# Where the rotation tables and the first weights stand in the order of DMA requests

## The edit

In SyncE's loop over the 32 x tiles, the table of group j was requested right after the second x tile of group j. Now the table of group j-1 is requested there, and the last table after the loop. The waits that belong to a table (for the rotation two groups earlier, which frees its buffer) are as before, for the table's own number. On GpSimd's queue the first value weights now wait for the first x tile to land, and the first key weights for the second.

```diff
--- before.py
+++ after.py
@@ -220,11 +220,9 @@
                 e.wait_ge(S["nrm"], i - 3)
             e.dma_start(out=xb[i % 4][:], in_=x[gr * 512 + (i % 4) * 128:gr * 512 + (i % 4 + 1) * 128, :]
                         ).then_inc(S["xl%d" % (i % 4)], 16)
-            if i % 4 == 1:
-                if j >= 2:
-                    e.wait_ge(S["ro"], 2 * (j - 1))
-                e.dma_start(out=tab[j % 2][:], in_=tabs[gr * 128:(gr + 1) * 128, :]
-                            ).then_inc(S["tb%d" % (j % 2)], 16)
+            if i % 4 == 1 and i >= 5:
+                table(e, j - 1)
+        table(e, 7)
         for n in range(STEPS):
             for k, (gr, behind) in enumerate(reload):
                 if WHEN[behind] == n:
@@ -279,6 +277,12 @@
         e.wait_ge(S["so"], 16 * 8)
         e.wait_ge(S["xst"], 16 * 8)
 
+    def table(e, j):
+        if j >= 2:
+            e.wait_ge(S["ro"], 2 * (j - 1))
+        e.dma_start(out=tab[j % 2][:], in_=tabs[ORDER[j] * 128:(ORDER[j] + 1) * 128, :]
+                    ).then_inc(S["tb%d" % (j % 2)], 16)
+
     def up_load(e, k):
         q = k % 32
         if k < 4:
@@ -309,7 +313,9 @@
 
     def gpsimd_prog(e):
         e.dma_start(out=id_bf[:], in_=ident[:]).then_inc(S["c_id"], 16)
+        e.wait_ge(S["xl0"], 16)
         e.dma_start(out=wv_sb[0][:], in_=wv[0:128, :]).then_inc(S["w_v01"], 16)
+        e.wait_ge(S["xl1"], 16)
         e.dma_start(out=wk_sb[0][:], in_=wk[0:128, :]).then_inc(S["w_k01"], 16)
         e.dma_start(out=wk_sb[1][:], in_=wk[128:256, :]).then_inc(S["w_k01"], 16)
         for j, gr in enumerate(ORDER):
```

## The program it belongs to

```python
n = layernorm(x)                                  # over the 2048 features
q, k, v = n @ wq, n @ wk, n @ wv
q, k = rope(q), rope(k)                           # x1*cos - x2*sin, x1*sin + x2*cos
...
x = x + layernorm(softmax(q k^T / 8) v @ wo)      # 4 query heads share a key head
h = relu(layernorm(x) @ sign(up).T * up_scale)
x = x + layernorm(h @ sign(down).T * down_scale * output_scale)
```

## The kernel as it stood

| what | value |
|---|---|
| time, median of 3 runs | 2480.0 us (2467.77 to 2736.42) |
| the profiled execution's own time | 2480.18 us |
| its span on the slowest core (core 2) | 2478.8 us |
| spans of the 8 cores | 2455.2 to 2478.8 us |
| TensorE busy | 2218.6 us, 90% |
| ScalarE busy | 1191.2 us, 48% |
| VectorE busy | 1043.3 us, 42% |
| chain that ended last | PE 84%, DMA 7%, DVE 5%, issue 3%, ACT 1% |
| x tiles on that chain | DMA xb<-x 5% of the span |

### One profiled run, no edit

The page is one execution under the profiler, slowest core; times in us unless marked ns, Lnnn a source line. Parts: engine busy times, 40 slices in busy tenths (PEclk is TensorE's granted clock), DMA queues, the critical chain, the costliest instruction groups (busy, mean ns, idle before and its releaser), DMA issues.

```text
span 2478.8 us, 36193 instructions; the slowest of 8 cores (2455.2 to 2478.8 us)
## 1 busy us (share of the span) xinstructions
PE 2218.6 (90%) x13262; PEld 885.4 (36%) x13440; DVE 1043.3 (42%) x1471; ACT 1191.2 (48%) x1265; POOL 121.4 (5%) x191
## 2 busy tenths in 40 slices
PE   3534589999999999998699999999999999999998
PEld 2423333333322222222222222234444444444443
DVE  3423454645556565546635445342360123220013
ACT  5425348888888788787588888850000000000000
POOL 0000000000000011002200000000000000000000
PEclk9866889999999999999799999999999999999999
DMA  8575446667479867685645444554452223342231
GB/s 233 159 178 178 152 88 135 138 159 162 79 180 240 158 122 138 114 144 135 163 97 111 101 99 103 112 128 131 85 187 77 77 102 135 103 153 85 77 111 68
DMA packets 77211, 322.23 MB, mean 130 GB/s; under 512 B 8944, under 2 KB 8944, under 8 KB 65264
## 3 DMA queue, kind: packets, MB, share of 16 engines
q0 software_dynamic: 26352, 120.63, 28.8%
q1 hardware_dynamic: 47232, 174.12, 20.8%
q10 hardware_dynamic: 3456, 25.17, 2.7%
HBM read 359.76 MB, written 65.01 MB: 171 GB/s over the span
## 4 chain that ended last, share of the span: by engine, by line
PE 84%; DMA 7%; DVE 5%; issue 3%; ACT 1%; POOL 0%; SPq 0%; DVEq 0%; ACTq 0%; POOLq 0%
PE P L478 18%; PE P L584 16%; PE P L495 13%; PE P L510 11%; PE P L519 6%; DMA xb<-x 5%; PE P L452 5%; PE P L461 4%; PE P L440 3%; PE P L432 2%; PE P L564 2%; PE P L413 2%; PE P L399 1%; PE P L387 1%; DVE xn L723 1%
## 5 line engine op out<-in xcount | busy, mean ns | idle before, releaser
L647 ACT ACTIVATE ex<-P 128x1024 bf16<-128x1024 f32 x1024 | 1041.4, 1024 | 276.1 <-PE P L495 275.9
L478 PE MATMUL P<-xn2T,upb 128*128 128x512 bf16 x1971 | 461.5, 380 | 11.2 <-ACT ex L647 3.2
L601 ACT ACTIVATE agg<-agg,epsb 128x1 f32<-128x1 f32 x24 | 7.0, 294 | 821.1 <-DVE agg L868 630.9
L510 PE MATMUL P<-ex,VT 128*64 128x512 bf16 x2048 | 322.2, 395 | 6.7 <-DVE pvs L789 6.6
L478 PEld LDWEIGHTS P<-xn2T,upb 128*128 128x128 fp8e4 x2048 | 186.9, 98 | 244.4 <-issue 41.4
L495 PE MATMUL P<-QB,KT 64*128 64x512 bf16 x1024 | 202.6, 393 | 13.7 <-ACT ex L647 11.6
L519 PE MATMUL P<-ex,ones 128*32 128x512 bf16 x2048 | 206.1, 392 | 0.0
L495 PE MATMUL P<-QA,KT 64*128 64x512 bf16 x1024 | 200.3, 388 | 5.1 <-DVE KT L710 3.3
L387 PE MATMUL P<-id_bf,xn 128*128 128x128 bf16 x512 | 42.2, 248 | 180.5 <-DVE xn L723 180.5
L584 PE MATMUL P<-dnb,hid_a 128*128 128x512 fp8e4 x896 | 195.7, 379 | 2.9 <-DVE y L779 1.7
L818 DVE TENSOR_SCALAR f0o<-f0i 128x2048 fp8e4<-128x2048 bf16 x128 | 157.1, 1227 | 22.7 <-DVE f0i L814 22.4
(11 more groups left out here) (110 smaller groups left out, 2045.9 us busy)
## 6 DMA issues: line engine op xcount, KB each, us to landing
xb<-x SPq DMA_DIRECT2D x32, 1024.0 KB, 13.4
f0i<-upw POOLq DMA_DIRECT2D x64, 512.0 KB, 7.6
f0i<-dnw POOLq DMA_DIRECT2D x64, 512.0 KB, 6.2
upb<-scr_up SPq DMA_DIRECT2D x64, 512.0 KB, 4.0
dnb<-scr_dn SPq DMA_DIRECT2D x56, 512.0 KB, 3.6
R<-xnsp SPq DMA_DIRECT2D x10, 2048.0 KB, 10.2
wq<-wq POOLq DMA_DIRECT2D x32, 512.0 KB, 6.9
scr_up<-f0o SPq DMA_DIRECT2D x64, 256.0 KB, 3.6
```

Of the source, the lines that this page charges most:

```text
L478: m = e.matmul(dst, upb[L % 4][:, (b % 2) * 2048 + k * 128:(b % 2) * 2048 + (k + 1) * 128], xn2T[:, k * 512:(k + 1) * 512], start=(k == 0) ...
L510: t = e.matmul(P[64 * h:64 * h + 64, 2048:2560], VT[:, pp * 4096 + kc * 128 + 64 * h:pp * 4096 + kc * 128 + 64 * h + 64], ex[:, (m % RING) ...
L647: e.activation(ex[:, (n % RING) * 1024:(n % RING + 1) * 1024], P[:, (n % 2) * 1024:(n % 2 + 1) * 1024], AF.Exp, bias=-20.0, scale=0.125).t ...
```

## Timing with the edit

Run time went down by 3.7%.

The changed kernel takes 2385.0 us (median of 4 runs, 2381.58 to 2386.32), the kernel before 2480.0 us in the same comparison (median of 3, 2467.77 to 2482.74). The ratio is 0.9627, with a 95% interval of 0.9586 to 0.9668: 3.7% faster, some 95 us. In some executions, of this comparison and of the others, the cores of one die ran at a lower clock than the rest and took over 1.5% longer; those times are left out.

A forecast was written before the change was run, and what follows sets the result against it. The prediction took the first stage to be bound by the arrival of x tiles, then by DMA work. 72 us from six groups plus 5 us at the start gave 2480 - 77 = 2403 us, stated as 2405 us, range 2375 to 2445.

The forecast's parts named there:

- the stage is bound by their arrival: First stage, up to about 340 us: bound by the arrival of x tiles; SyncE's six waits, 125.6 us, hold later x requests.
- I take two thirds of that as recovered: X-tile groups: of about 17.5 us idle DMA time per group, 12 us recovered in each of six groups, 72 us.
- The gaps that four x buffers and the casting weight loads were to leave: X-tile groups: remaining DMA gaps, the reason only two thirds of about 17.5 us idle per group was counted.
- The start: First x tiles: 2 MB of weights leave their way, 9 us at 218 GB/s, of which 5 us counted.
- the later stages keep their length: After the first stage: later stages keep their order, so the 77 us gain should last to the end.
- The other side: X stage: memory already gives its most, tiles land later, gaps close only a few us; about 2475 us; within 2%: chance 0.17.
- The later table: End of the x stage, part of the other side: the later table holds the stage's last rotation; time stays about 2475 us.

## Looking back

### Why the prediction was right, and where its sizes were off

The main cause of the measured outcome is one wait in SyncE's queue. Before, the request for a group's table stood right behind the group's second x tile and waited for the key rotation two groups earlier, which frees the table buffer; VectorE does that rotation only behind its first step on the last x tile requested by then. All x requests behind it stood still, six waits of 125.6 us in all, and the stage ran empty of x tiles: at one of them ScalarE stood idle for 28.93 us until the next tile landed. With each table one group later, the rotation has ended when the table's turn comes (only the last table still waits, 8.6 us), and attention begins 97.4 us earlier (251.74 against 349.10 us on the slowest cores; 90.6 us by the medians of the eight). The changed kernel with only this wait put back, and all transfers in their new order, took 2478.6 us, 0.999 of the kernel before [0.9965, 1.0014]; the kernel before with four table buffers, so that no table has moved and none waits, took 2395.48 us, 0.966 of it [0.9636, 0.9681].

Point by point:

- The forecast was 2405 us (2375 to 2445), faster by over 2%. Measured were 2385.0 us, 95 us faster where the prediction's sum had 77. That the wait holds x requests which depend on nothing it waits for, and that the stage is bound by their arrival, was right. The section treats requests from GpSimd; on SyncE's queue the trace agrees: after an x request at 99.81 us none followed until the table's at 121.20 us, and three x requests went out from 121.62 us on.
- The step that was mis-sized: "I take two thirds of that as recovered", 12 us in each of six groups, 72 us. Between the tenth and the last tile the change saved 91.6 us (243.10 to 151.54), 15.3 us for each of the six waits, which is 87% of the 17.5 us of idle DMA time that the prediction read in a group; by the medians of the eight cores it is 84.8 us, 14.1 us for each. Over the whole x stage the DMA engines' idle time fell from 114 us (0.37 of 309) to 20 us (0.09 of 217), at equal work (195 and 197 us). The gaps that four x buffers and the casting weight loads were to leave are much smaller than assumed.
- The start was put at 5 us, for weights that leave the way of the first tiles. The tenth tile starts 6.7 us earlier on the slowest cores, 5.5 us by the medians of the eight (69.1 to 63.5). By these medians the tables moved alone give 2.6 us and the weights moved alone 3.2 us. So the size was about right, but nearly half of it comes from the first table, which the sum did not have.
- What the early start is worth at the end is not shown by the times. With the weights moved alone two runs took 2479.66 and 2470.73 us, within or beside the 2475.62 to 2494.15 us of the kernel before. With the tables alone it was 2388.59, 2393.76 and 2418.59 us, with both parts 2381.58 to 2386.32 us; these are of two comparisons, and the intervals of their ratios to the kernel before overlap (0.961 to 0.975 and 0.959 to 0.967). The traces suggest that the six waits swallow an early start and that it lasts without them: moving the weights puts the last tile from 219.3 to 211.8 us where the tables are moved, and not ahead where they are not (307.2 against 303.4 us, medians of eight cores that lie up to 20 us apart).
- That the later stages keep their length held: 2129.7 us before and 2128.5 us after, from the first exponential to the end.
- The other side, that memory could not give more and each tile would land later with more in flight, did not come: a tile's median landing went from 13.4 to 12.7 us while the rate over the stage rose from 180 to 255 GB/s. The later table did no harm that shows: the last one waits 8.6 us, behind the last x request, and from the last tile to attention it takes 36.7 us against 35.9 us before.

What bounds the stage now is read from the trace and not tested: the DMA engines at a share of 0.91, against 141.7 us of PE, 135.7 us of ACT and 118.1 us of DVE in 217 us.

### What to carry to other kernels

In a queue that carries several streams in one order, look at each wait for what stands behind it. Here a wait for a buffer that comes free late stood ahead of the requests that feed the work which frees it; to put it behind them and to double the buffers gave the same time for the stretch (151.5 and 151.1 us). The tell was a queue that waits for a compute engine (125.6 us) while the DMA engines were busy for 0.63 of the stage and PE, ACT and DVE each for under half of it. Look at such a wait before the order at the start: an early start of a few us in front of it brought nothing here that could be told from none. And do not take the sum of the waits for the gain: the waits for the normalisation grew by 42 us when these 125.6 us shrank to 8.6.

### What the runs showed of the hardware that was not expected

With the DMA engines busy for 0.91 of the stage in place of 0.63, the x tiles landed no later; the stores of the other queue and the tables did. Requests and median landing (count, KB each, us) in the kernel before, 0 to 349 us:

```profile
xb<-x SPq DMA_DIRECT2D x32, 1024.0 KB, 13.4
xnsp<-R POOLq DMA_DIRECT2D x7, 2048.0 KB, 9.7
tab<-tabs SPq DMA_DIRECT2D x8, 512.0 KB, 9.3
```

And in the changed kernel, 0 to 252 us:

```profile
xb<-x SPq DMA_DIRECT2D x32, 1024.0 KB, 12.7
xnsp<-R POOLq DMA_DIRECT2D x7, 2048.0 KB, 13.1
tab<-tabs SPq DMA_DIRECT2D x8, 512.0 KB, 13.6
```

The x tiles land in 12.7 us in place of 13.4 (the longest in 22.7 in place of 28.6), the stores of the transposed groups in 13.1 in place of 9.7, and the tables in 13.6 in place of 9.3. One reason can be that before, requests released by a wait went out three at a time and shared the engines with each other; this was not tested.
